# A graph layer's opening phases: node table evicted two pairs behind, keys in long rows, value bias moved, score slices beside the key-value steps

**Trace summary.** One profiled execution on the slowest core, in us unless ns is written; L12 is line 12 of the kernel. 1 busy time (PEld: TensorE's weight loads), 2 busy tenths in 40 slices (PEclk: granted clock), 3 DMA queues, 4 the chain that ended last, 5 costly groups with the idle time before them and its releaser, 6 DMA issues.

```text
span 2751.5 us, 60131 instructions
## 1 busy us (share of the span) xinstructions
PE 2554.4 (93%) x21564; PEld 2239.1 (81%) x21565; DVE 2110.0 (77%) x8585; ACT 1435.9 (52%) x4051; POOL 1708.0 (62%) x1779
## 2 busy tenths in 40 slices
PE   5457779999999999999999999999999999999997
PEld 4434468888888888888888888888888888888886
DVE  6234368888888888888888888888888888888864
ACT  3223236556555555655556565555655556565653
POOL 0271237777777777676777767777777777767700
PEclk9999989999999999999999999999999999999998
DMA  8961224444444444444444444444444444444400
GB/s 228 262 169 53 74 68 130 118 125 124 124 126 122 130 119 124 126 123 129 118 128 121 125 125 123 129 120 124 126 124 126 121 130 120 125 124 125 123 16 5
DMA packets 177039, 333.84 MB, mean 121 GB/s; under 512 B 62168, under 2 KB 118880, under 8 KB 176224
## 3 DMA queue, kind: packets, MB, share of 16 engines
q0 software_dynamic: 84768, 256.61, 34.9%
q1 hardware_dynamic: 84000, 58.48, 7.7%
q10 hardware_dynamic: 7968, 14.83, 1.8%
HBM read 308.86 MB, written 20.93 MB: 120 GB/s over the span
## 4 chain that ended last, share of the span: by engine, by line
PE 87%; DVE 6%; ACT 4%; DMA 2%; issue 1%; SPq 0%; ACTq 0%; DVEq 0%
PE bank_agg L821 28%; PE bank_d L935 13%; PE bank_d L908 7%; PE bank_d L915 6%; PE bank_d L842 6%; PE bank_scores L794 4%; PE bank_t L783 4%; PE bank_agg L842 4%; PE bank_d L773 3%; PE bank_d L877 2%; PE bank_max L805 2%; PE bank_d L897 2%; DMA block_x<-xn_turned 1%; ACT onehot_t L626 1%; PE bank_d L884 1%; PE bank_d L764 1%
## 5 line engine op out<-in xcount | busy, mean ns | idle before, releaser
L542 POOL DMA_INDIRECT gathered_rows<-node_table,src_idx x1764 | 1702.2, 965 | 842.3 <-issue 565.5
L821 PE MATMUL bank_agg<-gathered_rows,weights 128*128 128x257 f32 x3528 | 805.0, 383 | 0.0
L821 PEld LDWEIGHTS bank_agg<-gathered_rows,weights 128*128 128x128 f32 x3528 | 665.0, 191 | 91.6 <-issue 4.3
L639 ACT ACTIVATE weights<-far_mask,exp_bias 128x128 f32<-128x128 bf16 x1764 | 554.6, 389 | 230.0 <-PE bank_agg L821 230.0
L1171 DVE SCALAR_TENSOR_TENSOR max_partial<-far_mask,scores,max_partial 128x128 f32<-128x128 bf16 x1470 | 408.6, 347 | 8.8
L626 ACT ACTIVATE onehot_t<-bank_t 128x768 bf16<-128x768 bf16 x294 | 234.9, 799 | 294.1 <-PE bank_t L783 294.1
L935 PE MATMUL bank_d<-xn_t,w_expert 128*128 128x128 f32 x3136 | 385.5, 279 | 0.0
L1148 DVE TENSOR_SCALAR far_mask<-iota_b,dst_local 128x128 bf16<-128x128 bf16 x1764 | 377.3, 268 | 5.3 <-DVE dst_local L1135 0.3
L935 PEld LDWEIGHTS bank_d<-xn_t,w_expert 128*128 128x128 f32 x3136 | 364.4, 193 | 6.6
L683 ACT ACTIVATE h_ff<-bank_d,col_vectors 128x128 f32<-128x128 f32 x588 | 162.4, 377 | 79.3 <-PE bank_d L935 78.7
L908 PE MATMUL bank_d<-xn_t,w_ff 128*128 128x128 f32 x1568 | 200.2, 282 | 0.9 <-ACT xn_t L654 0.9
(11 more groups left out here) (191 smaller groups left out, 3246.1 us busy)
## 6 DMA issues: line engine op xcount, KB each, us to landing
gathered_rows<-node_table,src_idx POOLq DMA_INDIRECT x1764
own_rows<-node_table SPq DMA_DIRECT2D x49, 128.5 KB
gathered_rows<-in_xpad SPq DMA_DIRECT2D x7, 896.0 KB, 10.8
block_x<-xn_turned SPq DMA_DIRECT2D x49, 128.0 KB, 2.1
xn_t_loaded<-xn_turned SPq DMA_DIRECT2D x49, 128.0 KB, 2.1
block_x<-in_xpad SPq DMA_DIRECT2D x49, 128.0 KB, 2.8
block_x<-node_table SPq DMA_DIRECT2D x49, 128.0 KB, 3.2
out<-result SPq DMA_DIRECT2D x49, 128.0 KB, 2.5
```

The lines of the kernel that those rows point to most:

```text
L542: nc.gpsimd.indirect_dma_start(out=rows[:, par, j, :], out_offset=None, in_=table, in_offset=bass.IndirectOffsetOnAxis(ap=src_i[:, place, ...
L639: ins = nc.scalar.activation(wgt[:, j % (RING * PT), :], farm[:, par, j, :], ACT.Exp, bias=ebias[:, par, j:j + 1])
L821: ins = pe.matmul(b_a[:, 0:AGG], wgt[:, j % (RING * PT), :], rows[:, par, j, 0:AGG], start=(j == 0), stop=(j == CH - 1))
```

**Old kernel.**

- time, median of 3: 2756.81 us (2755.15 to 2757.55)
- profiled execution: 2753.26 us, span 2751.5 us
- mean granted TensorE clock: 0.988
- busy: PE, DVE, ACT, POOL: 93%, 77%, 52%, 62%
- 0 to 20 us: PE, DVE busy: 0.00, 14.15 us
- 80 to 100 us: PE, DVE, ACT busy: 18.14, 4.51, 9.09 us
- 120 to 140 us: PE, DVE, ACT busy: 0.00, 0.00, 0.00 us
- 180 to 200 us: PE, DVE, ACT busy: 12.89, 9.71, 4.20 us
- 320 to 340 us: PE, DVE, ACT busy: 16.46, 5.77, 4.38 us
- 400 to 420 us: PE, DVE, ACT busy: 19.52, 16.78, 8.40 us

**Task.**

```python
xn = LN(x)
# graph attention over the edges and one self edge for each node, SMALL = 25
q, k = tanh(xn @ Wq + bq), xn @ Wk + bk
w = sum(q[src] * k[dst], 1) / 5
gnn = segment_sum(softmax_by_dst(w)[:, None] * xn[src], dst)
# linear attention over all nodes, 8 heads of 32
kphi, v = phi(xn @ MK + bk2), xn @ MV + bv2          # phi(x) = x + 1 if x > 0 else exp(x)
kv, ksum = einsum('lhd,lhe->hde', kphi, v), kphi.sum(0)
mix = two_layer_norms_and_ffn(xn, phi(xn @ MQ + bq2) @ kv / (phi(xn @ MQ + bq2) @ ksum) @ Wo + bo)
x = x + gnn + mix
out = x + moe_top2_of_8(LN(x))
```

**Change tried.** The node-table phase: TensorE's transposes rotate over three banks instead of two; ScalarE evicts two pairs behind its normalization, not one, and makes a part's query rows some pairs later; TensorE's scores run two pairs behind its transposes. The statistics groups are cut otherwise, and `block_ranges` stands after `add_bias(1)`. The small keys are stored as 128 rows of 49 blocks, not as 6272 rows. The remaining weights are loaded one transfer for each key-value step from step 4 on, not all ahead of the steps. In a key-value step ScalarE copies the values out of the bank without their bias, VectorE forms kphi of the step before first, then adds the key bias; the value bias times the sum of kphi is added once in `kv_blocks`. VectorE's scores of the first two blocks are cut into three slices, one beside a step, with two mask operations after it.

```diff
-STATS = [(0, 1), (2, 3), (4, 5), (6,)]
+STATS = [(0,), (1, 2), (3, 4), (5, 6)]
...
+AHEAD = """t0 e0 t1 + + + k0 e1 t2 e2 t3 + + + k1 e3 + + + k2 t4 + + + k3 e4 t5 e5 + + + k4 + + + k5 + + + mx + mt +
+           me""".split()
+FIRST = """w0 w1 t0 e0 t1 a0 w2 + a1 w3 e1 + k0 a2 w4 t2 e2 + + a3 w5 k1 t3 + a4 w6 e3 + k2 a5 w7 t4 + a6 w8 e4 + k3 a7
+           t5 + a8 e5 mg + + k4 + + + k5 + + + mx + mt + me + + + + + + + + +""".split()
...
-        knode = nc.dram_tensor("node_keys", (NPAD, 3 * SM), BF16).ap()
+        knode = nc.dram_tensor("node_keys", (P, NB, 3 * SM), BF16).ap()
...
-        tr_ps = [b_s, b_m]
+        tr_ps = [b_s, b_m, b_a]
...
-            sp.dma_start(knode.rearrange("(b p) k -> p b k", p=P), kparts).then_inc(f_ks, 16)
+            sp.dma_start(knode, kparts).then_inc(f_ks, 16)
...
-                sp.dma_start(kcur[:, par, :], knode[bass.ds(s * P, P), :]).then_inc(M["key"][par], 16)
+                sp.dma_start(kcur[:, par, :], knode[:, s, :]).then_inc(M["key"][par], 16)
...
-            for j in range(len(PAIRS) + 2):
+            for j in range(len(PAIRS) + 6):
                 if j < len(PAIRS):
                     f_norm(j)
-                if 0 <= j - 1 < len(PAIRS):
-                    f_turn(j - 1)
+                if 0 <= j - 2 < len(PAIRS):
+                    f_turn(j - 2)
                 for i, (lo, hi) in enumerate(PARTS):
-                    if j == min((hi + 1) // 2 + 1, len(PAIRS) + 1):
+                    if j == (hi - 1) // 2 + 5:
                         f_rows(i)
-
-            load_weights(((rv, rowvec.broadcast_to([P, R_END])), (s_wq, wq), (s_wo, wo), (s_w1, w1), (s_w2, w2), (s_rw, rw),
-                          (s_e1, ew1), (s_e2, ew2), (s_eb2, eb2)), s_wload)
+            later = iter(((rv, rowvec.broadcast_to([P, R_END])), (s_wq, wq), (s_wo, wo), (s_w1, w1), (s_w2, w2), (s_rw, rw),
+                          (s_e1, ew1), (s_e2, ew2), (s_eb2, eb2)))
 
             def kv_step(i):
                 if i < NB:
                     act.wait_ge(f_km[0], at(f_km, i))
+                    nc.scalar.activation(vaug[:, i % 2, :, 0:P], kv_ps[i % 2][:, D:2 * D].rearrange("p (c n) -> p c n", c=2),
+                                         ACT.Copy).then_inc(f_v[0], 1)
                     nc.scalar.activation(km[i % 2], kb[i % 2], ACT.Relu, scale=-1.0).then_inc(f_kr[0], 1)
                     act.wait_ge(f_kr[0], at(f_kr, i))
                     nc.scalar.activation(km[i % 2], km[i % 2], ACT.Exp, scale=-1.0).then_inc(f_ke[0], 1)
+                if i >= 4:
+                    load_weights(itertools.islice(later, 1), s_wload)
...
             def f_transpose(j):
                 pe.wait_ge(f_xn[0], at(f_xn, j))
-                if j >= 2:
-
-                    pe.wait_ge(f_xt[0], at(f_xt, j - 2))
+                if j >= 3:
+
+                    pe.wait_ge(f_xt[0], at(f_xt, j - 3))
...
-            for j in range(len(PAIRS) + 1):
+            for j in range(len(PAIRS) + 2):
                 if j < len(PAIRS):
                     f_transpose(j)
-                if j >= 1:
-                    f_scores(j - 1)
+                if j >= 2:
+                    f_scores(j - 2)
...
             def kv_step(i):
+                if 1 <= i <= NB:
+                    b = i - 1
+                    dve.wait_ge(f_ke[0], at(f_ke, b))
+                    if b >= 2:
+
+                        dve.wait_ge(f_acc[0], at(f_acc, b - 2))
+                    v.scalar_tensor_tensor(kphi[b % 2], kb[b % 2], 1.0, km[b % 2], ALU.add, ALU.max).then_inc(f_kphi[0], 1)
                 if i < NB:
                     dve.wait_ge(f_kv[0], at(f_kv, i))
                     if i == 0:
                         dve.wait_ge(s_kvload, 16 * 3)
                     v.tensor_tensor(kb[i % 2], kv_ps[i % 2][:, 0:D], f_bk[:, :], ALU.add).then_inc(f_km[0], 1)
-                    v.tensor_tensor(vaug[:, i % 2, :, 0:P], kv_ps[i % 2][:, D:2 * D].rearrange("p (c n) -> p c n", c=2),
-                                    f_bv[:, :].rearrange("p (c n) -> p c n", c=2), ALU.add)
-                if 1 <= i <= NB:
-                    b = i - 1
-                    dve.wait_ge(f_ke[0], at(f_ke, b))
-                    v.scalar_tensor_tensor(kphi[b % 2], kb[b % 2], 1.0, km[b % 2], ALU.add, ALU.max).then_inc(f_kphi[0], 1)
...
+                        v.scalar_tensor_tensor(kvm[r, c, r], f_bv[r, c * P + HD * q:c * P + HD * (q + 1)], ksum[r, c:c + 1],
+                                               kva_ps[r, c, r], ALU.mult, ALU.add)
...
+                def kv_and_slices(i):
+                    kv_step(i)
+                    next(running[0], None)
+                    for _ in range(2):
+                        one_more()
```

More of the change, by code:

```diff
@@ L1 @@
 from contextlib import ExitStack
+import itertools
 import numpy as np
@@ L62, with numbered @@
            y1 s1 me""".split()
[L65 to L81, removed]
+AHEAD = """t0 e0 t1 + + + k0 e1 t2 e2 t3 + + + k1 e3 + + + k2 t4 + + + k3 e4 t5 e5 + + + k4 + + + k5 + + + mx + mt +
+           me""".split()
+FIRST = """w0 w1 t0 e0 t1 a0 w2 + a1 w3 e1 + k0 a2 w4 t2 e2 + + a3 w5 k1 t3 + a4 w6 e3 + k2 a5 w7 t4 + a6 w8 e4 + k3 a7
+           t5 + a8 e5 mg + + k4 + + + k5 + + + mx + mt + me + + + + + + + + +""".split()
+def numbered(orders):
+    count = iter(range(NB + 2))
+    return [[f"p{next(count)}" if stage == "+" else stage for stage in order] for order in orders]
+AHEAD, FIRST = numbered((AHEAD, FIRST))
+assert FIRST[-1] == f"p{NB + 1}"
 def at(signal, step, n=None):
@@ L199, in graph_block @@
         i_down, i_up = iotas[:, 0:NT], iotas[:, NT:2 * NT]
+        ksum = sb("k_phi_sum", [P, 2])
         vaug = sb("v_and_one", [P, 2, 2, P + 1])
@@ L266, in graph_block @@
         f_qk, f_qb, f_q = sig("f_qk_ready"), sig("f_qk_biased"), sig("f_q_ready")
-        f_kr = sig("f_kmin_negated")
+        f_kr, f_v = sig("f_kmin_negated"), sig("f_v_ready")
         f_sp = sig("f_self_product")
@@ L466, in further @@
                 load_edges(b, 2, V, (c + 1) * CH)
-                sp.dma_start(kcur[:, 0, :], knode[bass.ds(b * P, P), :]).then_inc(V["key"][2], 16)
+                sp.dma_start(kcur[:, 0, :], knode[:, bass.ds(b, 1), :].rearrange("p b k -> p (b k)")).then_inc(V["key"][2], 16)
                 sp.dma_start(own[:, 0, :], state[bass.ds(b * P, P), 0:AGG]).then_inc(V["own"][2], 16)
@@ L593, in f_turn @@
                     act.wait_ge(f_xs[j % 4], 16 * (j // 4))
-                nc.scalar.activation(pair_xt[j % 4][:, 0:n * D], tr_ps[j % 2][:, 0:n * D], ACT.Copy).then_inc(f_xt[0], 1)
+                nc.scalar.activation(pair_xt[j % 4][:, 0:n * D], tr_ps[j % 3][:, 0:n * D], ACT.Copy).then_inc(f_xt[0], 1)
             def f_rows(i):
@@ L719, in f_transpose @@
                 pe.wait_ge(f_xn[0], at(f_xn, j))
-                if j >= 2:
-                    pe.wait_ge(f_xt[0], at(f_xt, j - 2))
+                if j >= 3:
+                    pe.wait_ge(f_xt[0], at(f_xt, j - 3))
                 for i, b in enumerate(PAIRS[j]):
                     for c in range(2):
-                        ins = pe.transpose(tr_ps[j % 2][:, (2 * i + c) * P:(2 * i + c + 1) * P],
+                        ins = pe.transpose(tr_ps[j % 3][:, (2 * i + c) * P:(2 * i + c + 1) * P],
                                            nrow[:, b, c * P:(c + 1) * P], identf[:, :])
@@ L743, in _ @@
             pe.wait_ge(s_fload, 16 * 3)
-            for j in range(len(PAIRS) + 1):
+            for j in range(len(PAIRS) + 2):
                 if j < len(PAIRS):
                     f_transpose(j)
-                if j >= 1:
-                    f_scores(j - 1)
-            pe.wait_ge(s_more, 1)
-            pe.matmul(total_ps, cols[:, 6:7], ones[:, :], start=True, stop=True).then_inc(s_sum, 1)
+                if j >= 2:
+                    f_scores(j - 2)
+                if j == 22:
+                    pe.wait_ge(s_more, 1)
+                    pe.matmul(total_ps, cols[:, 6:7], ones[:, :], start=True, stop=True).then_inc(s_sum, 1)
             pe.wait_ge(s_const, 1)
@@ L762, in kv_step @@
                     pe.wait_ge(f_kphi[0], at(f_kphi, b))
+                    pe.wait_ge(f_v[0], at(f_v, b))
                     for c in range(2):
@@ L1079, in self_score @@
                 v.tensor_reduce(selfs[:, lo:hi], selfp[:, 0:hi - lo, :], AX.X, ALU.add).then_inc(f_self, 1)
-            for group in STATS[:2]:
-                statistics(group)
+            statistics(STATS[0])
             dve.wait_ge(s_fload, 16 * 3)
@@ L1085, in _ @@
             v.tensor_scalar(bq1[:, :], cv[:, V_BQ:V_BQ + 2], 1.0, None, ALU.add)
+            statistics(STATS[1])
             statistics(STATS[2])
@@ L1088, in _ @@
             statistics(STATS[3])
+            add_bias(1)
             block_ranges()
-            add_bias(1)
             add_bias(2)
-            for i in range(3, len(PARTS)):
-                self_score(i - 3)
-                add_bias(i)
+            self_score(0)
+            add_bias(3)
+            self_score(1)
```

(68 more changed lines are left out.)

**Effect.** Change in run time: -4.1%.

The kernel takes 2642.69 us (median, 2640.57 to 2643.51); the ratio to the kernel before is 0.9585, interval 0.9569 to 0.9602, so 114 us or 4.1% less. The forecast was 2669 us.

What follows compares the result with a forecast made beforehand. The prediction took a serial chain through TensorE to bound the first 375 us. Keys 33 us, steps 47 and node table 8 sum to 88 us, all on the path, so 2669 us, range 2640 to 2702.

Steps and rivals of the forecast that it cites:

- The block steps keep their time: Block steps behind the first 375 us: each keeps its 48.5 us, as the change acts only ahead of them.
- The key store in long rows and the later weights take 33 us from the wait for the first turned block: Start of the key-value phase: the 39.59 us wait behind the key store falls to about 6 us, 33 us less.
- The node table gives 8 us: Node-table phase: ScalarE's query-bias waits, 15.6 us, become mostly hidden, but stores keep DMA engines near full: 8 us.
- The key-value phase falls from 227 to 180 us, 47 us: Key-value phase: steps fall from 3.6 to 2.5 to 2.7 us; TensorE has some 155 us of work: 47 us.
- The late weights may cost some microseconds: Key-value steps 4 to 12: weights, gathers and turned blocks share the DMA engines, which may cost some microseconds.
- The strongest rival: Key-value steps: kphi delays and starved loads make steps 4.5 us, eating 41 us saved: 2765 us; chance of slower 0.02.

**Why the direction was right and the sum too small.**

The main cause of the 114 us is that TensorE waits far less for other engines and for the DMA engines in what were the first 375 us: its first key-value product starts 50.4 us earlier, and in the key-value phase behind it TensorE is idle for 21.4 us and not 66.9. The largest single piece is the order of two operations on VectorE inside a key-value step. With kphi of the step before formed ahead of this step's key bias, and nothing else changed, the kernel took 2718.13 us against 2758.7 for the kernel before in the same comparison, 40.6 us less. With that one move undone, the changed kernel took 2665.04 us, 22 us more than its 2642.69. Before, kphi stood behind this step's product on VectorE, and the sum on TensorE behind kphi, so product 1.73, key bias 0.42, value bias 0.33, kphi 0.34 and sum 0.71 went one after the other, 3.6 us. Moved ahead, kphi is made while TensorE computes the product, and TensorE's wait for it fell from 37.0 us in the phase (26.3 + 10.7) to 2.5. The Trainium skill, in "Perfetto Trace Analysis", section "Optimization Strategies", says to look for the engines that block the critical path while the matmul engine idles; the trace agrees, since VectorE held TensorE while itself busy for 9.71 of 20 us (180 to 200 us).

The prediction's claims one by one:

- *The block steps keep their time.* Right: 2376.3 us before, 2375.5 after.
- *The key store in long rows and the later weights take 33 us from the wait for the first turned block.* Right, at 35.4: the wait fell from 39.59 to 4.18 us. Each part does something alone: with long rows the first product came 12.4 us after its load was issued (26.6 us less in all), with late weights 29.04 us after it, behind a store of 28.1 us (12.3 us less in all, of which the shorter wait is 10.6). The Trainium skill, in "DMA: Bandwidth & Descriptors", section "Issuing engines are not separate DMA queues", says that transfers interleave on the same 16 DMA engines whichever engine started them. The traces agree: weights issued by ScalarE slowed a store issued by SyncE, 40.0 us with them beside it and 28.1 without.
- *The node table gives 8 us.* This term was set at half of what it measured: the node-table part alone made the kernel 16.1 us faster, and its traced gain is 14.7 us. The wait of 15.6 us that ScalarE had for query biases was read rightly as the thing to go; it fell to 4.5. The discount was wrong: it was argued that near-full DMA engines would take a part back. The DMA share in that phase rose from 0.80 to 0.92 and still nothing waited long, ScalarE's longest wait for a stored pair being 3.8 us. TensorE's idle time ahead of its transposes and scores fell from 34.5 us (28.1 + 6.4) to 20.7 (20.4 + 0.3), most of that the start of the phase.
- *The key-value phase falls from 227 to 180 us, 47 us.* The mechanism was right, the term too small: it fell to 167.18 us, 60.0 less. Two sizes in the estimate were off. The work of TensorE was put at 155 us and is 145.8. Most of that is the sum, read at 0.71 us from a step in which TensorE had just waited for kphi; without such a wait sums take 0.45 and 0.69 by turns, and a step 2.29 us and not 2.44, which is 7.4 us in 49 steps. And 25 us were kept for stalls where 21.4 stand idle. The order of kphi alone made the phase 40.8 us shorter. With VectorE's scores of a group whole again in the changed kernel it took 179.19 us, 12.0 more (9.1 us in the median time).
- *A saving that the estimate did not name is TensorE's clock.* Before, products behind a hold-up ran slowly: the one that started at 235.34 us took 3.43 us, not 1.73. The granted clock in the 5 us ahead of it was 0.50, the lower of its two levels (1.2 and 2.4 GHz), and from 225 to 230 us TensorE had been busy for 0.48 us. Over the phase it was 0.90 before and 0.97 after, and the products of the 49 blocks were busy for 101.8 and 95.3 us. So about 6.5 of the 60 us are products at a higher clock, not waits as such.
- *The late weights may cost some microseconds.* Likely right: behind the first, products waited 8.0 us in five pieces for turned blocks, while DMA moved 353 GB/s (120 to 140 us) against 229 in the 20 us before. With kphi first alone and the weights early, steps as short as 2.16 us had no such wait but the first, with gathers running beside them too. With late weights and steps of 3.28 us (kphi behind the key bias again) all waits for turned blocks came to 1.9 us. So the waits seem to need both late weights and short steps; no run put the weights back early in the changed kernel, and this stays not shown.
- *The strongest rival*, that slices and masks on VectorE delay kphi until steps take 4.5 us, did not come about: the slices took the hold-up away. It is whole scores that delay kphi, 5.66 us for such a step in the kernel with kphi first alone. Its sum does not come out either: 49 steps of 4.5 and not 3.6 us, less the 41 us saved, give about 2760 us and not 2765.

The four parts tried alone come to 95.6 us (26.6 + 12.3 + 40.6 + 16.1), of the 114. The remainder lies in the phase: 60.0 less 40.8 leaves 19.2, and undoing the slices in the changed kernel costs 12.0. In this rest are also TensorE's waits for edge masks (18.6 us before, 8.5 after) and for row maxima (9.0 and 1.3). How the other 7 us divide between ScalarE's copy of the values, the order of the stages and masks, and the 8.0 us lost to the loads was not tried.

**What to carry to other kernels.**

Where an engine's step has work for this block and for the one before, put the work that another engine waits for first: look in the chain for a product that is followed by two or three operations of another engine before the next matrix work. After that, cut long work on that engine to pieces that fit the gap, since one whole group made its step 5.66 us long and not 2.16 once the chain was open; cutting all 12 groups was worth 12.0 us. A small store ahead of a phase deserves the same look as a big one: ask how many rows it is, and what else was sent to the DMA engines just ahead of it.

**What the runs showed of the hardware.**

- The key store of 918.8 KB in 6272 rows of 150 bytes took 28.1 us without the weights beside it, 33 GB/s (940,800 bytes), and 4.4 us in 128 rows of 7350 bytes, 214 GB/s. The two do not differ in the rows alone: gathers ran beside the long store for nearly all of its time, from 113.93 us on, and beside the short one from 94.43 us on, for some 3 us. With the weights beside both, where the rows are the only change, it was 40.0 and 10.2 us.
- A group of four matrix instructions that follows others without a gap ends sooner than one that starts after a wait (0.45 and 0.69 us against 0.71), so steps read from a waiting chain overstate what is left when the wait is gone: 2.44 us by the rows of before, 2.29 measured. The ends of these instructions are modelled in the profile; the starts, 4.57 us for two steps, are not.
- The granted clock that the profile shows ahead of the first slow stretch is to be read with care. In the kernel before it reads 1.00 from 148.05 to 160 us, yet the first two products there took 6.44 us and later ones 1.73 each.
